# A four-layer graph network: a new front, a new order, and 24 norms moved from VectorE to ScalarE

### What is the reference?

```python
# x: 128 graphs x 64 nodes x 512, adj: 64x64 per graph; H = (adj != 0)
def layer0(x):      # hypergraph convolutions, D and B from H and the first row of adj
    h = layer_norm(relu(D * (H @ (B * (H.T @ (x @ W1.T)))) + b1), gamma, beta)   # 1024 wide
    return D * (H @ (B * (H.T @ (h @ W2.T)))) + b2 + x
def layer1(x):      # s = (x @ w) @ a ; A = exp(leaky(8 tanh((s_i + s_j) / 8))) * adj, rows rescaled
    return A @ x @ w
def layer2(x):      # three graph convolutions, relu behind the first two
    return adj @ (relu(adj @ (relu(adj @ (x @ W1) + b1) @ W2) + b2) @ W3) + b3
def layer3(x):      # 8-head attention with mask, adjacency and distance terms
    return attention(x @ W_qkv) @ W_out + b_out
for layer in (layer0, layer1, layer2, layer3):
    x = norm(x + layer(x))      # (x - mean) / sqrt(var + eps), no scale and no shift
```

### What does the change do?

The identity matmuls are gone from the list. The bias rows of layer 0's second weight and of layer 1's vector are loaded by a DMA that broadcasts to all partitions; the two rows of the first bias are loaded as two partitions, split into a high and a low part, and broadcast by two float32r matmuls each. The first weight piece is issued from the SyncE queue behind the first x tile instead of from the ScalarE queue. The value columns of layer 3's weight are loaded and split on their own, ahead of layer 2's weights. The 24 norms x1, x2 and x3 are done by ScalarE as scale * x + shift, with shift = -mean * scale from GpSimd. The list has a new order throughout.

```diff
-POOL_RESTS = range(8, 22)
+POOL_RESTS = range(8, 20)
-h.0 wm.0 wm.1 S.0 br.0 hd.0 w.0 xb.0 rs1.0 br.1 tx.0 txe.0 txe.1 tx.1 wm.2 w.1 br.2 ya.0 yb.0 ya.1 ya.2 w.2 w.3 ya.3 h.1 relu.0 st1.0 yb.1
+h.0 S.0 hd.0 bs.0 tx.0 wc.0 rs1.0 txe.0 w.0 br.0 w.1 br.1 txe.1 tx.1 ya.0 ya.1 rs1.1 w.2 ya.2 w.3 yb.0 h.1 yb.1 bv.0 relu.0 xb.0 relu.1 yb.2
...
+V_COLUMNS = ap["L3_Wqkv"].rearrange("(k p) (h i d) -> i p k h d", p=P, i=3, d=DHEAD)[2]
+for i, k in enumerate((slice(0, 2), slice(2, 4))):
+    pieces.append((V_COLUMNS[:, k], raw2[i], Vh[:, k, :], Vl[:, k, :], None))
...
 # SyncE queue
         load_columns(sp, 0)
         load_x(0)
+        load_weights(sp, 0)
         load_x(1)
...
+        sp.dma_start(b2_all, ap["L0_b2"].partition_broadcast(P)).then_inc(bias_in, 16)
+        sp.dma_start(wa_all[:, :], ap["L1_a"].partition_broadcast(P)).then_inc(bias_in, 16)
...
 # GpSimd
+        def shift(c):
+            return pool.tensor_scalar(col(c, NM), col(c, MV), col(c, RS), -1.0, ALU.mult, ALU.mult)
             if step == "rs3":
                 rstd(c, n, mv3, EPS).then_inc(rs3, 1)
+                pool.wait_ge(rs3, 2 * n - 1)
+                shift(c).then_inc(rs3, 1)
...
 # ScalarE
-        for row, name, n in ((b1_all, "L0_b1", DH), (b2_all, "L0_b2", D), (wa_all, "L1_a", D)):
-            act.dma_start(row[0:1, 0:n], ap[name].rearrange("(o n) -> o n", o=1)).then_inc(rows_in, 16)
-        load_weights(act, 0)
+        act.dma_start(b1_rows, ap["L0_b1"].rearrange("(o n) -> o n", o=2)).then_inc(rows_in, 16)
+        def norm(dst, src, c):
+            return act.activation(dst, src, ACT.Identity, bias=col(c, NM), scale=col(c, RS))
+            if step == "x2":
+                act.wait_ge(rs3, 2 * n)
+                norm(R[:, c, 0:D], R[:, c, 0:D], c).then_inc(x2_ok, 1)
...
 # VectorE
-            if step == "x2":
-                dve.wait_ge(rs3, n)
-                norm(R[:, c, 0:D], R[:, c, 0:D], c).then_inc(x2_ok, 1)
...
 # TensorE
-            if step == "br":
-                pe.wait_ge(rows_in, 3 * 16)
-                row = (b1_all[0:1, 0:D], b1_all[0:1, D:DH], b2_all[0:1, :], wa_all[0:1, :])[t]
-                pe.matmul(BR_HOME[t], ones[0:1, 0:1].to_broadcast([1, P]), row, start=True, stop=True).then_inc(rows_ps, 1)
+            if step == "br" and t < 2:
+                alone(b1_split, 2)
+                for i, row in enumerate((b1_hi, b1_lo)):
+                    mm = pe.matmul(BR_HOME[t], row_of[:, t:t + 1].to_broadcast([2, P]), row, start=i == 0, stop=i == 1)
+                mm.then_inc(rows_ps, 1)
-            if step == "wm":
-                for k in range(3 if t else 8):
-                    pe.matmul(psA[3][:, 0:P], ident[:, :], ident[:, :], start=True, stop=True)
```

More of the change, by code:

```diff
@@ L42 @@
 MASKED = 2.0 ** 100
-POOL_RESTS = range(8, 22)
+POOL_RESTS = range(8, 20)
 SCHEDULE = [(step, int(index)) for step, index in (entry.split(".") for entry in """
-h.0 wm.0 wm.1 S.0 br.0 hd.0 w.0 xb.0 rs1.0 br.1 tx.0 txe.0 txe.1 tx.1 wm.2 w.1 br.2 ya.0 yb.0 ya.1 ya.2 w.2 w.3 ya.3 h.1 relu.0 st1.0 yb.1
-yb.2 yb.3 relu.1 br.3 xb.1 tx.2 st1.1 txe.2 hd.1 wc.0 S.1 y1.2 w.4 w.5 gs.0 bv.0 txe.3 tx.3 t2.0 xb.2 bv.1 t2e.0 bv.2 w.6 y1.3 bv.3 w.7 t2.1
-gs.1 rs1.1 ra.0 t2e.1 y2.0 w.8 bv.4 rs1.2 rs1.3 relu.2 rs2.0 wa.0 relu.3 u.0 rs2.1 w.9 y2.1 t2.2 st1.2 gs.2 st1.3 z1.0 xb.3 rs2.2 p.0 gs.3
@@ L51 @@
[L51 to L62, removed]
@@ L63 @@
-x4.5 av.7 z4.6 wo.6 wo.7 z4.7 x4.6 x4.7 rs5.7
+h.0 S.0 hd.0 bs.0 tx.0 wc.0 rs1.0 txe.0 w.0 br.0 w.1 br.1 txe.1 tx.1 ya.0 ya.1 rs1.1 w.2 ya.2 w.3 yb.0 h.1 yb.1 bv.0 relu.0 xb.0 relu.1 yb.2
+st1.0 ya.3 st1.1 yb.3 tx.2 gs.0 txe.2 S.1 bv.1 t2.0 hd.1 gs.1 w.4 w.5 bv.2 y1.2 xb.1 w.6 tx.3 w.7 txe.3 bv.3 w.8 t2e.0 rs1.2 t2.1 y1.3 br.2
+t2e.1 relu.2 bv.4 relu.3 gs.2 y2.0 t2.2 st1.2 rs1.3 ra.0 wa.0 y2.1 t2.3 y2.2 st1.3 sb.0 u.0 xb.2 z1.0 t2e.2 sb.1 rs2.0 u.1 gs.3 p.0 y2.3
+xb.3 sb.2 t3.0 z1.1 t3.1 y3.0 rs2.1 u.2 p.1 w.9 t2e.3 z1.2 t3.2 tx.4 y3.1 p.2 x1.0 x1.1 f.0 f.1 y1.4 u.3 x1.2 rs2.2 z1.3 t3e.0 t3e.1 rs2.3
@@ new lines @@
+f.2 z2.0 p.3 t3e.2 txe.4 xb.4 tx.5 rs3.0 rs3.1 x2.0 u.4 sb.3 xb.5 y3.2 rs1.4 y1.5 z2.1 t3.3 rs3.2 xb.6 x1.3 t2.4 txe.5 f.3 rs1.5 xb.7 rs3.3
+u.5 x2.1 relu.4 st1.4 w.10 z2.2 gs.4 relu.5 t3e.3 u.6 x2.2 rs1.6 t2e.4 txe.6 w.11 z2.3 st1.5 x2.3 rs2.4 relu.6 st1.6 tx.6 rs1.7 z1.4 y3.3
+y1.6 gs.5 tx.7 txe.7 t2e.5 x1.4 y2.4 p.4 relu.7 f.4 w.12 t2.5 u.7 st1.7 y1.7 z1.5 rs2.5 gs.6 gs.7 t2e.6 sb.4 t2e.7 y2.5 p.5 t2.6 w.13 z1.6
+w.14 f.5 rs2.6 w.15 p.6 t2.7 x1.5 x1.6 z1.7 y2.6 sb.5 t3e.4 p.7 f.6 t3e.5 rs2.7 w.16 y2.7 z2.4 x1.7 w.17 sb.6 t3.4 rs3.4 t3.5 w.18 t3e.6 f.7
@@ new lines @@
+x2.4 y3.4 w.19 z2.5 sb.7 t3.6 y3.5 rs3.5 m0.0 z2.6 t3e.7 y3.6 m0.1 t3.7 x2.5 g0.0 w.20 y3.7 m0.2 x2.6 z2.7 g0.1 g0.2 m0.3 m1.0 w.21 m1.1
+x2.7 w.22 w.23 g0.3 g1.0 g1.1 m2.0 rs3.6 m1.2 m1.3 b3.0 m2.1 b3.1 rs3.7 g2.0 cm.0 g1.2 z3.0 g1.3 x3.0 b3.2 b3.3 z3.1 g2.1 rs4.0 m2.2 x3.1
+m2.3 za.0 xp.0 g2.2 xp.1 z3.2 z3.3 x3.2 x3.3 g2.3 qk.0 rs4.1 xp.2 xp.3 s.0 s.1 sm.0 sm.1 qk.1 v.0 bo.0 rs4.2 v.1 ta.0 s.2 rs4.3 s.3 ta.1
+av.0 sm.2 v.2 sm.3 z4.0 wo.0 bo.1 bo.2 v.3 av.1 ta.2 m0.4 wo.1 ta.3 av.2 x4.0 g0.4 wo.2 z4.1 m0.5 x4.1 rs5.0 rs5.1 m1.4 bo.3 b3.4 av.3 g0.5
@@ L64 @@
+z4.2 b3.5 g1.4 m1.5 rs5.2 z4.3 cm.1 m0.6 rs5.3 wo.3 g1.5 m2.4 m0.7 g0.6 g2.4 z3.4 g0.7 rs4.4 m2.5 m1.6 b3.6 x4.2 rs4.5 z3.5 m1.7 b3.7 g2.5
+x3.4 x3.5 g1.6 x4.3 g1.7 m2.6 xp.4 bo.4 rs4.6 xp.5 m2.7 g2.6 rs4.7 rs5.4 bo.5 x3.6 z3.6 x3.7 z3.7 g2.7 qk.2 xp.6 s.4 xp.7 s.5 bo.6 sm.4 v.4
+sm.5 qk.3 ta.4 bo.7 v.5 rs5.5 s.6 s.7 av.4 ta.5 sm.6 z4.4 v.6 sm.7 wo.4 v.7 x4.4 av.5 ta.6 ta.7 rs5.6 z4.5 wo.5 av.6 rs5.7 x4.5 av.7 z4.6
+wo.6 z4.7 wo.7 x4.6 x4.7
 """.split())]
@@ L120, in build @@
     VE, RS, S, RI, CI, PZ = range(6)
-    QZ = 24
+    QZ, NM = 24, 26
     MV, BN, NMX, NB, SUM, REC, RLA = 6, 8, 16, 24, 32, 40, 48
@@ L137, in build @@
     VEC_HOME = 0
+    b1_rows, b1_hi, b1_lo = F[0:2, :, :].rearrange("p c j -> p (c j)"), Th[0:2, CH - 1, D:DH], Tl[0:2, CH - 1, D:DH]
+    row_of = Tl[0:2, 2, 0:2]
     def by_graph(bank2, h):
         return bank2[:, h, 0:CH * HX].rearrange("p (c i) -> p c i", c=CH)
-    BR_HOME = (psB[0], psB[1], psA[3], psB[3])
+    BR_HOME = (psB[0], psB[1])
     def flat2(W, k):
@@ L165, in build @@
     W1_PIECES, W2_PIECES, FIRST = 4, 8, len(pieces)
+    V_COLUMNS = ap["L3_Wqkv"].rearrange("(k p) (h i d) -> i p k h d", p=P, i=3, d=DHEAD)[2]
+    for i, k in enumerate((slice(0, 2), slice(2, 4))):
+        pieces.append((V_COLUMNS[:, k], raw2[i], Vh[:, k, :], Vl[:, k, :], None))
+    LATE = len(pieces)
     for n, (name, (hi, lo)) in enumerate(zip(("L2_W1", "L2_W2", "L2_W3", "L3_Wout"), (G1hl, G2hl, G3hl, WO))):
@@ L169, in build @@
     PLAIN = len(pieces)
-    V_PIECES = PLAIN + KD
+    QK_PIECES = PLAIN + KD
     raw_qkv = [W.rearrange(pattern) for W, pattern in (
@@ L237, in heads @@
         return W.rearrange("p (h d) -> p h d", d=DHEAD)
-    consts_ok, ident0, S_zero, AA_zero, KB_zero, ones_ok = sems("consts_ok ident0 S_zero AA_zero KB_zero ones_ok")
+    consts_ok, ident0, S_zero, AA_zero = sems("consts_ok ident0 S_zero AA_zero")
     vec_in, cols_ps, cols_sb, bv_ok, v_ps, v_sb, wac_ok = sems("vec_in cols_ps cols_sb bv_ok v_ps v_sb wac_ok")
-    rows_in, rows_ps, rows_sb, masks_in, AT_in, adj_in, rsa_ok = sems("rows_in rows_ps rows_sb masks_in AT_in adj_in rsa_ok")
+    rows_in, rows_ps, rows_sb, masks_in, AT_in, adj_in, rsa_ok, bias_in, b1_split = sems("rows_in rows_ps rows_sb masks_in AT_in adj_in rsa_ok bias_in b1_split")
     load_in = [sem(f"load_in{i}") for i in range(FIRST)]
@@ L280, in load_weights @@
     def load_weights(queue, i):
+        if FIRST <= i < LATE:
+            for k in range(2):
+                queue.dma_start(pieces[i][1][:, k, :].rearrange("p (h d) -> p h d", d=DHEAD), pieces[i][0][:, k]).then_inc(loaded(i)[0], 16)
+            return
         queue.dma_start(pieces[i][1], pieces[i][0]).then_inc(loaded(i)[0], 16)
@@ L297, in loaded @@
             return load_in[i], 16
+        if i < LATE:
+            return load_in[i - FIRST], 3 * 16
         if i < PLAIN:
-            return load_in[i - FIRST], 2 * 16
-        return (load_in[i - PLAIN], 3 * 16) if i - PLAIN < KD - 1 else (load_in[W2_PIECES], 2 * 16)
+            return load_in[i - LATE], (4 if i < LATE + 2 else 2) * 16
+        return (load_in[i - PLAIN], (5 if i < PLAIN + 2 else 3) * 16) if i - PLAIN < KD - 1 else (load_in[W2_PIECES], 2 * 16)
     @block.sync
@@ L352, in _ @@
             load_weights(sp, i)
+        sp.wait_ge(b1_split, 2)
         sp.dma_start(An[:, :, :], ap["adj"][:, :, :]).then_inc(adj_in, 16)
@@ L358, in _ @@
         sp.dma_start(mcol[:, :, :], ap["mask_cols"]).then_inc(masks_in, 16)
-        for i in range(FIRST + CH, PLAIN - 1):
-            wait_rests(sp, W1_PIECES + i - FIRST - CH + 1)
-            sp.wait_ge(bv_ok, 2 * (i - FIRST - CH + 1))
+        for i in range(LATE + CH, PLAIN - 1):
+            wait_rests(sp, W1_PIECES + i - LATE - CH + 1)
+            sp.wait_ge(bv_ok, 2 * (i - LATE - CH + 1))
             load_weights(sp, i)
@@ L364, in _ @@
```

(90 more changed lines are left out.)

### What did one profiled run look like?

One profiled execution on the slowest core, in us unless ns is written; L12 is line 12 of the kernel. 1 busy time (PEld: TensorE's weight loads), 2 busy tenths in 40 slices (PEclk: granted clock), 3 DMA queues, 4 the chain that ended last, 5 costly groups with the idle time before them and its releaser, 6 DMA issues.

```text
span 370.9 us, 6149 instructions; the slowest of 8 cores (364.2 to 370.9 us)
## 1 busy us (share of the span) xinstructions
PE 360.7 (97%) x2351; PEld 310.3 (84%) x2351; DVE 251.6 (68%) x482; ACT 133.4 (36%) x330; POOL 93.4 (25%) x134
## 2 busy tenths in 40 slices
PE   8999999999999999999999999999999999999994
PEld 6687878888888888788888899878888889899883
DVE  3558999978596978898555826189645566351985
ACT  2616426221332352645432323445322230261620
POOL 1105023324043167993000540002050101000011
PEclk9689999999999999999999999999999999999999
DMA  7985310062000136242411100000000000000002
GB/s 206 321 245 124 114 58 0 0 201 66 21 18 13 34 128 196 70 142 101 122 33 28 39 7 4 0 2 28 32 12 2 28 2 29 2 3 0 2 31 85
DMA packets 12420, 23.63 MB, mean 64 GB/s; under 512 B 2259, under 2 KB 3171, under 8 KB 12390
## 3 DMA queue, kind: packets, MB, share of 16 engines
q1 hardware_dynamic: 11776, 22.29, 19.2%
q10 hardware_dynamic: 614, 0.93, 0.9%
HBM read 19.02 MB, written 4.19 MB: 63 GB/s over the span
## 4 chain that ended last, share of the span: by engine, by line
PE 96%; DVE 2%; ACT 1%; issue 0%; POOL 0%; POOLq 0%; DVEq 0%
PE ps L943 19%; PE ps L944 19%; PE ps L947 19%; PE ps L937 14%; PE ps L1091 4%; PE ps L1093 4%; PE ps L1092 4%; PE ps L1116 2%; PE ps L998 2%; PE ps L1007 1%; PE ps L1011 1%; PE ps L1014 1%; PE ps L1110 1%; PE ps L979 1%; PE ps L1102 1%; PE ps L1071 1%
## 5 line engine op out<-in xcount | busy, mean ns | idle before, releaser
L425 POOL TENSOR_SCALAR sm<-sm 128x1 f32<-128x1 f32 x40 | 14.0, 350 | 210.0 <-DVE sm L719 170.8
L631 DVE TENSOR_TENSOR Tl<-ps,Th 128x512 fp32r<-128x512 f32 x72 | 48.0, 682 | 25.4 <-ACT Th L599 9.5
L943 PE MATMUL ps<-W2h,Th 128*128 128x512 f32 x96 | 38.7, 403 | 0.7 <-ACT Th L565 0.7
L944 PE MATMUL ps<-W2l,Th 128*128 128x512 f32 (+1 forms) x100 | 38.0, 382 | 0.0
L943 PE MATMUL ps<-W1h,Th 128*128 128x512 f32 x80 | 31.8, 397 | 0.0
L944 PE MATMUL ps<-W1l,Th 128*128 128x512 f32 x80 | 31.2, 390 | 0.0
L427 POOL TENSOR_TENSOR sm<-sm,mhalf 128x1 f32<-128x1 f32 x40 | 25.5, 637 | 3.3
L581 ACT ACTIVATE R<-R 128x512 f32<-128x512 f32 x16 | 10.0, 632 | 40.5 <-DVE R L835 40.5
L947 PE MATMUL ps<-W2h,Tl 128*128 128x512 f32 x96 | 24.4, 389 | 0.0
L612 ACT ACTIVATE E<-E,sm 128x64 f32<-128x64 f32 x64 | 21.4, 335 | 6.4 <-DVE sm L872 6.4
L835 DVE TENSOR_TENSOR R<-ps,E 128x512 f32<-128x512 f32 x16 | 10.8, 689 | 17.2 <-PE ps L947 14.4
(11 more groups left out here) (218 smaller groups left out, 930.1 us busy)
## 6 DMA issues: line engine op xcount, KB each, us to landing
X<-in_x SPq DMA_DIRECT2D x8, 256.0 KB, 6.2
E<-in_L_W SPq DMA_DIRECT2D x4, 512.0 KB, 8.6
x<-R SPq DMA_DIRECT2D x8, 256.0 KB, 2.2
X<-x SPq DMA_DIRECT2D x8, 256.0 KB, 2.8
out<-E SPq DMA_DIRECT2D x7, 256.0 KB, 2.0
E<-in_L_W1T SPq DMA_DIRECT2D x3, 512.0 KB, 10.8
E<-in_L_Wqkv SPq DMA_DIRECT2D x2, 768.0 KB, 4.4
AA<-in_L_W2T SPq DMA_DIRECT2D x2, 512.0 KB, 15.0
```

Source lines behind the costliest of these rows:

```text
L425: pool.tensor_scalar(col(c, VE), col(c, MV + 1), eps, None, ALU.add).then_inc(ve, 1)
L631: return dve.tensor_tensor(lo, full, hi.bitcast(F32), ALU.subtract)
L943: pe.matmul(dst, hi[k], W[0][k], start=k == 0, stop=False)
L944: pe.matmul(dst, hi[k], W[1][k], start=False, stop=False)
```

### How long did it take before?

| | |
|---|---|
| time, median of 2 runs | 373.13 us (373.04 to 373.23) |
| profiled execution, its own time | 372.77 us |
| its span on the slowest core, core 5 | 370.9 us |
| spans of all cores | 364.2 us (core 3, mean granted clock 0.999) to 370.9 us (core 5, 0.985) |
| busy on core 5 | TensorE 360.7, VectorE 251.6, ScalarE 133.4, GpSimd 93.4 us |

### What happened to the run time?

Run time went up by 5.5%.

The changed kernel takes 391.97 us (median of 13 runs), against 372.73 us before (10 runs): a ratio of 1.0553, interval 1.051 to 1.0596. The forecast was 366.5 us, with 362.0 to 371.5 as its range.

What follows compares the result with a forecast made beforehand. TensorE was taken as the bound, busy 360.7 of 370.9 us. From core 3: 364.2 - 3.9 + 4 - 0.5 = 363.8 us; with 0.8 for the slowest core and 1.9 outside the profiled span, 366.5 us, range 362.0 to 371.5.

Steps and rivals of the forecast that it cites:

- the granted clock spreads the cores: All cores run the same work, so their spread of 364.2 to 370.9 us comes from the granted clock.
- the clock at half: In the front before, core 5 had 0.56 between 10 and 20 us, about 4.4 us of full-speed work; core 3 lost nothing.
- the sum: From core 3, the fastest: 364.2 - 3.9 + 4 - 0.5 = 363.8 us; with 0.8 and 1.9 us added, 366.5 us.
- TensorE's idle behind the front: About 3 us of TensorE idle behind the front that moving the 24 norms off VectorE could fill; 0.5 us counted.
- The strongest way to no gain: One core's clock at half for 14 us of the front, 3 us more loss; norms waiting on ScalarE's queue, 4 more; 374 us.
- The 3.9 us that were to leave TensorE's path: In the front: broadcast row and six identity records 1.8 us, fourth row 1.1 us, first two rows as float32r pairs 1 us.
- The two broadcast rows: First two rows in the front go from full float32 to two-row float32r pairs, put at 1 us saved.
- The 4 us that were to come back through the cold front: Without identity matmuls every core begins the front at half clock, some 8 us of it, so 4 us lost on each.
- their last six records: Six identity records on core 3, with the broadcast row between 10.19 and 12.00 us; 1.8 us together to leave TensorE's path.
- The norms: The 24 norms take 15.3 us from VectorE; 0.5 us of gain counted for filling TensorE's idle behind the front.
- The cost of a norm moved: Each norm takes 640 ns from VectorE and adds one GpSimd operation of 350 ns to the wait for its tile.

### Why was the prediction wrong?

The main cause of the 5.5% is one place in the new list. TensorE's next step behind the second mixing matrix needs tile 0's statistics, and these are not ready: the engine stands idle for 3.4 us on every core at about 27 to 31 us. With that the granted clock falls to half for 3 to 7 us on seven of the eight cores, and at about 40 us it falls to 0.81 on six of them for 161 us; in every run at least one pair of cores had a mean clock near 0.91, as those six had. At 0.81 eight matmuls take 2.10 us instead of 1.81, so 161 us lose 22. This is shown from three sides: with 16 identity matmuls in the idle time and nothing else changed the kernel took 370.85 us; with the projection put back between the two steps 370.45 us; and the kernel before, with only this one step moved so that TensorE idles there for 3.8 us, took 396.66 us.

Point by point:

- That TensorE bounds the kernel and that the granted clock spreads the cores held, and should have led to the question of which steps of the new order can leave TensorE idle. The forecast knew only the clock at half, as in the front before (0.56 between 10 and 20 us on core 5); the level that cost the time, 0.81, did not occur in the execution that it was read from.
- The step that failed is the sum's treatment of the order and of the clock behind it: the forecast took TensorE's idle behind the front as about 3 us that the norms could fill, counted 0.5 us gained, and had no term for a clock below full once the front was over. In place of it stood 3.4 us of new idle at one place, and 22 us lost to the 0.81 that followed. The new list shows the place: before, a projection (y1.2) and a mixing (tx.3) lie between the second mixing matrix (S.1) and TensorE's step that needs the statistics (t2.0); after, TensorE has nothing to do between them. The two cores that the 0.81 spared ended at 367.0 and 367.3 us, where the sum said 363.8 for the fastest. That this is about the 3.4 us of the idle is in part chance, as other terms were off too: with the idle closed by order the cores still took 366.8 to 368.3 us. The rest, from there to 390 us, is the clock.
- The strongest way to no gain was said to be half clock in the front and norms waiting on ScalarE, 374 us. The clock was the right suspect, at another place, level and length.
- The 3.9 us that were to leave TensorE's path were too much. The two broadcast rows were to save 1 us of them; their four new matmuls run from 9.45 to 11.42 us on core 2, 1.97 us at half pace, where the two old ones took 1.98 us on core 3. With the identity matmuls back and the gap closed, the four run from 9.96 to 11.05 us on core 4, which does save 0.9 us, but TensorE waits 0.9 us ahead of them for the low parts of the rows. In the changed kernel the first-layer matmuls start at 13.15 us on core 2, against 12.00 us on core 3 before.
- The 4 us that were to come back through the cold front, the start at half pace without identity matmuls, were about right for the half pace and too much as a net cost. On core 2 of the changed kernel TensorE starts at 5.25 us and reaches its full pace just before 15.67 us, about 10 us where some 8 were forecast. But with the gap closed, cores that kept their clock took 365.5 to 366.1 us with the identity matmuls and 366.8 to 368.3 us without them (on two chips): leaving them out costs about 2 us net, where the sum, 4 less 0.8 for their last six records, has 3.2.
- The norms were undersized. With them back on VectorE in the new order, gap closed, cores that the 0.81 spared took 372.4 to 374.6 us, 6 us more than with ScalarE's norms on the other chip, with TensorE idle for 3.8 us between 120 and 200 us. In the order before, with VectorE's norms, that stretch of core 5 held 0.8 us of idle. This suggests that most of the 6 us belongs to the pairing of order and norms (VectorE's norm also took 806 ns there, against 640 before); ScalarE's norms in the order before were not run.
- The cost of a norm moved as read in one part: GpSimd's extra operation took 304 ns each. ScalarE's norm took 815 ns, VectorE's 640. The Trainium skill (ScalarE: Activation LUTs, "What ACT_TABLE_LOAD costs") has 186 ns + 0.833 ns an element, and about 93 ns for each operand read from a column, so an estimate of 799 ns for 512 elements with such a scale and bias; the trace agrees, with 815 ns, and with 629 ns for the relu of the same size without them, where the same working gives an estimate of 613.

What stays open is how idleness turns into 0.81. The half clock alone does not do it: with the identity matmuls back in the front all eight cores fell to half behind the gap and, in that execution, only one pair went on to 0.81. Whether it matters that all eight cores idle at the same time was not tested.

Nor is this gap the only way to low clocks. The kernel before had cores at mean clocks of 0.81 to 0.88 in 5 of its 19 runs on the chip where the gap was filled and closed (418.3 to 419.9 us), and pairs at 0.914 to 0.922 in all 7 runs on another chip (390.47 us). With the gap closed by order, pairs at 0.846 to 0.922 came in 1 of 10 runs on the first chip and in 5 of 9 on the other. No trace shows one of these runs. So it is shown that the gap brought low clocks in every run that had it, and that filling it took them away in 10 of 10 runs; it is not shown that a kernel without such a gap is free of them.

With the gap closed, the change is worth 0.3% (ratio 0.9971, interval 0.9945 to 0.9998), not the 1.8% that was forecast. The cold front costs about 2 us of the difference, and TensorE still idles for 4.8 us between 20 and 60 us, in waits of up to 1.2 us for the high and low parts of projections, where the kernel before idles for 1.6 us (core 3).

### What carries over to other kernels?

When a diff reorders a kernel bound by TensorE, walk the new list for each step whose input is made by a chain over other engines and ask what TensorE has to do meanwhile; here one such place made 3.4 us of idle and cost 21. With all eight cores at work, price an idle TensorE by the clock behind it, not by its length. Where the wait can't be moved, matmuls that nobody reads can be cheap: here 16 of them gave back 21 us.

### What did the hardware show that was not expected?

- A level of the granted clock of 0.81, on pairs of cores (0 and 1, 2 and 3, and so on: a pair goes together or not at all), that lasted 161 us in each of the three kernels whose trace shows it: 38 to 199.5, 40.5 to 201.75 and 41.5 to 202.5 us. In the changed kernel TensorE was busy without a break from 160 to 240 us, around its end.
- The Trainium skill (TensorE: Matmul & The Clock Gate, Part 1) tells of a peak-current limit that takes a whole die to 13/16 of the clock once three of its cores run dense matmuls, and holds it while the load lasts. The level agrees, 0.81 against 0.8125. The rest does not here: cores 0 and 1 were at 0.81 while cores 2 and 3 of the same die were at 1.00 from 36 us on, it ended under full load, and the kernel before ran eight dense cores at 1.00 behind its front in the profiled execution. Here the measurement decides.
- At 0.81 the matmuls ran at 0.862 of their pace (1.81 against 2.10 us for eight).
- On core 2 of the changed kernel the clock records read 1.00 at the start, though matmuls of 512 columns start every 0.43 us from 10 to 15 us and every 0.23 us from 15.67 us. So the pace of the first microseconds is read from the matmuls' spacing, not from the recorded clock.
